# A first cross-attention's key norms, weight folding and mask moved between the steps of a recurrence

## What was changed

Context, Wk and the folding's weights are loaded earlier, on other queues. Inside the recurrence, from step 15 on, TensorE issues one part of a key-norm unit after each step, and after every fourth step one product of the folding; ScalarE squares each head with its accumulator as the sum (eight operations for a unit). The low parts are subtracted on VectorE in steps 10 to 14, and the mask is made in steps 60 to 63. What is left over follows the last step, and the folding stage is gone.

```diff
@@ -155,6 +155,8 @@
         def _(act):
             for dst, src in pairs[1::2]:
                 act.dma_start(dst, src).then_inc(s_needed, 16)
+            for dst, src in urgent:
+                act.dma_start(dst, src).then_inc(s_urgent, 16)
 
...
+        LOW_AT, FILL_FROM, CAP_AT = 10, 15, 60
+        PIECES = [(wk0, wk_high, wk_low, i * 512, (i + 1) * 512) for i in range(2)] +                  [(ctx_in, ctx_high, ctx_low, off(4 * i), off(4 * i + 4) if i < 2 else S) for i in range(3)]
+        BESIDE = (L - FILL_FROM) // 4
         TG = L // 4
         EARLY = (TG - 1) // 2
         xs = x_steps
@@ -211,11 +237,47 @@
                 pe.matmul(pred[:, p, 0:B], k["wrT"][:, :], m[:, 1 - p, :], start=False,
                           stop=True).then_inc(s_pred, 1)
 
+            def norm_product(s, part):
+
+                c = s // 2
+                if s == 0 and part == 0:
+                    pe.wait_ge(s_low, len(PIECES))
+                if part == 0 and s >= 2:
+                    pe.wait_ge(s_sq, s - 1)
+                at, heads = slice(off(c), off(c) + rows(c)), slice(512 * (s % 2), 512 * (s % 2) + 512)
+                left = ctx_low if part == 2 else ctx_high
+                right = wk_low if part == 1 else wk_high
+                m = pe.matmul(knb[0:rows(c), s % 2, :], left[:, at], right[:, heads], start=(part == 0), stop=(part == 2))
+                if part == 2:
+                    m.then_inc(s_kn, 1)
+
+            def fold_product(h):
+
+                j, i = h % 2, h // 2
+                if h == 0:
+                    pe.wait_ge(s_gate, 5)
+                    pe.wait_ge(s_early, 16 * len(early))
+                pe.matmul(zp[:, j + 2 * (i // 4), (i % 4) * D:(i % 4 + 1) * D],
+                          wvT[64 * j:64 * j + 64, i, :], wo[64 * j:64 * j + 64, i, :],
+                          start=True, stop=True).then_inc(s_wvo, 1)
+
             for t in range(1, L):
                 predict(t, t % 2)
+                if t >= FILL_FROM:
+                    s, part = (t - FILL_FROM) // 4, (t - FILL_FROM) % 4
+                    if part < 3:
+                        norm_product(s, part)
+                    elif BESIDE - 16 <= s < BESIDE:
+                        fold_product(s - (BESIDE - 16))
+            for s in range(BESIDE, NS):
+                for part in range(3):
+                    if (s - BESIDE, part) >= (0, (L - FILL_FROM) % 4):
+                        norm_product(s, part)
 
         @block.sync
         def _(sp):
+            for dst, src in early:
+                sp.dma_start(dst, src).then_inc(s_early, 16)
             for dst, src in pairs:
                 sp.dma_start(dst, src).then_inc(s_load, 16)
             sp.wait_ge(s_load, 16 * len(pairs))
@@ -230,6 +292,8 @@
                 pool.tensor_scalar(zg, zg, negkeep[:, 0:1], None, ALU.mult).then_inc(s_late, 1)
                 pool.wait_ge(s_late, 2 * g - 1)
                 pool.tensor_tensor(cg, zg, cg, ALU.mult).then_inc(s_late, 1)
+            pool.wait_ge(s_late, 6)
+            pool.memset(kss[:, :, :], 1.0).then_inc(s_unused, 1)
 
         @block.scalar
         def _(act):
@@ -238,6 +302,30 @@
                 act.wait_ge(s_z, g + 1)
                 act.activation(z[:, g * TG:(g + 1) * TG, :].rearrange("p t b -> p (t b)"),
                                zp[:, g, 0:TG * B], ACT.Sigmoid, bias=k["bg"][:, 0:1]).then_inc(s_gate, 1)
+            for i, (whole, high) in enumerate(((wk0, wk_high), (ctx_in, ctx_high))):
+                act.wait_ge(s_urgent, 32)
+                act.activation(high[:, :], whole[:, :], ACT.Copy).then_inc(s_high, 1)
+            act.wait_ge(s_unused, 1)
+            for s in range(NS):
+                r = rows(s // 2)
+                act.wait_ge(s_kn, s + 1)
+                if s < BESIDE:
+                    for h in range(8):
+                        t = act.activation(sq[s % 2][0:r, h, :], knb[0:r, s % 2, h * HD0:(h + 1) * HD0], ACT.Square,
+                                           accum_out=kss[0:r, s // 2, 8 * (s % 2) + h:8 * (s % 2) + h + 1])
+                    t.then_inc(s_sq, 1)
+                else:
+                    if s >= BESIDE + 2:
+                        act.wait_ge(s_sum, s - BESIDE - 1)
+                    act.activation(sq[s % 2][0:r, :, :].rearrange("p h e -> p (h e)"), knb[0:r, s % 2, :],
+                                   ACT.Square).then_inc(s_sq, 1)
+                if s == BESIDE - 1:
+                    act.wait_ge(s_nw, 2)
+                    act.activation(wkq[:, :, :], wkT[:, :, :], ACT.Copy, scale=norm_w[:, 0:1]).then_inc(s_wkq, 1)
+            act.wait_ge(s_wvo, 16)
+            for bank in range(2):
+                act.activation(wvo[:, 8 * (bank // 2) + bank % 2:8 * (bank // 2) + bank % 2 + 7:2, :],
+                               zp[:, bank, :].rearrange("p (a d) -> p a d", a=4), ACT.Copy).then_inc(s_wvo_evac, 1)
 
         @block.vector
         def _(dve):
@@ -272,7 +360,43 @@
             for t in range(1, L):
                 if t == 2 * EARLY + 1:
                     dve.wait_ge(s_late, 6)
+                mask = k["mask_bias"]
+                if t == CAP_AT:
+                    dve.wait_ge(s_early, 16 * len(early))
+                    dve.tensor_tensor(norm_w[:, :], k["qnw"][:, :], k["knw"][:, :], ALU.mult).then_inc(s_nw, 1)
+                    dve.tensor_tensor(norm_row[:, :], k["qnw_row"][0:SP_MAX, :], k["knw_row"][0:SP_MAX, :],
+                                      ALU.mult).then_inc(s_cap, 1)
+                    dve.tensor_copy(len_f[:, :], k["lens"][:, :]).then_inc(s_cap, 1)
+                if t == CAP_AT + 1:
+                    dve.wait_ge(s_nw, 1)
+                    dve.tensor_scalar(norm_w[:, :], norm_w[:, :], HD0 ** -0.5, None, ALU.mult).then_inc(s_nw, 1)
+                    dve.wait_ge(s_cap, 2)
+                    dve.tensor_reduce(cap[:, :], norm_row[:, :], AX_X, ALU.max, apply_absolute_value=True).then_inc(s_cap, 1)
+                if t == CAP_AT + 2:
+                    dve.wait_ge(s_cap, 3)
+                    dve.tensor_scalar(cap[:, :], cap[:, :], HD0 ** 0.5, None, ALU.mult).then_inc(s_cap, 1)
+                    dve.tensor_tensor(mask[:, :, :], k["row_of"][:, :].unsqueeze(1).to_broadcast([SP_MAX, B, CH]),
+                                      over_heads(len_f[:, :], CH), ALU.is_ge).then_inc(s_mask, 1)
+                if t == CAP_AT + 3:
+                    dve.wait_ge(s_mask, 1)
+                    dve.wait_ge(s_cap, 4)
+                    dve.tensor_scalar(mask[:, :, :], mask[:, :, :], MASKED, cap[:, 0:1], ALU.mult,
+                                      ALU.subtract).then_inc(s_mask, 1)
                 step(t, t % 2)
+                if LOW_AT <= t < LOW_AT + len(PIECES):
+                    whole, high, low, lo, hi = PIECES[t - LOW_AT]
+                    dve.wait_ge(s_high, 1 if whole is wk0 else 2)
+                    dve.tensor_tensor(low[:, lo:hi], whole[:, lo:hi], high[:, lo:hi].bitcast(F32),
+                                      ALU.subtract).then_inc(s_low, 1)
+            for s in range(BESIDE, NS):
+                r = rows(s // 2)
+                dve.wait_ge(s_sq, s + 1)
+                dve.tensor_reduce(kss[0:r, s // 2, 8 * (s % 2):8 * (s % 2) + 8], sq[s % 2][0:r, :, :], AX_X,
+                                  ALU.add).then_inc(s_sum, 1)
+            dve.wait_ge(s_wvo, 16)
+            for bank in range(2, 4):
+                dve.tensor_copy(wvo[:, 8 * (bank // 2) + bank % 2:8 * (bank // 2) + bank % 2 + 7:2, :],
+                                zp[:, bank, :].rearrange("p (a d) -> p a d", a=4)).then_inc(s_wvo_evac, 1)
 
...
-def fold_weights(nc, k, wkT, wvT, wo, wkq, wvo, parts):
...
-def cross_attention_0(nc, k, ctxT_d, ctxN_d, x, xT, wq, wkq, wvo, ctx_in, ctx_high, ctx_low, wk_high, wk_low, ahead):
+def cross_attention_0(nc, k, ctxT_d, ctxN_d, x, xT, wq, wkq, wvo, ctx_in, ctx_high, ctx_low, wk_high, wk_low, kss, ahead):
...
 
-        before = [("q", 1), ("q", 2)] + [("k", s) for s in range(8)] + [("t", 3), ("t", 4)]
-        for s in range(8, NS):
-            before.append(("k", s))
-            if s in (10, 12, 14, 16):
-                before.append(("a", 5 + (s - 10) // 2))
-
...
@@ -700,10 +737,10 @@
 
             def square(j, s):
                 r = rows(s // 2)
-                act.wait_ge(s_kn, NS * j + s + 1)
-                if not (isinstance(j, int) and j == 0 and s < 2):
-                    act.wait_ge(s_ss, NS * j + s - 1)
-                act.activation(sq[0:r, s % 2, :], norm_bank(j, s)[0:r, 0, :], ACT.Square).then_inc(s_sq, 1)
+                act.wait_ge(s_kn, NS * (j - 1) + s + 1)
+                if not (isinstance(j, int) and j == 1 and s < 2):
+                    act.wait_ge(s_ss, NS * (j - 1) + s - 1)
+                act.activation(sq[0:r, s % 2, :], knb[0:r, 0, :], ACT.Square).then_inc(s_sq, 1)
 
...
@@ -737,14 +775,11 @@
                     if prep and s == 21:
                         key_root(b + 1)
 
+            key_root(0)
```

(96 more changed lines are left out.)

## What the kernel has to compute

```python
def step(h, inp):                      # 100 steps, one after the other
    x_t, z_t = inp                     # z = sigmoid(x @ Wg.T + bg)
    pred_x = h @ Wr.T + br
    error = x_t - pred_x
    h_new = decay_factor * h + one_minus * (z_t * error)
    return (h_new, h_new)
...
qh = rms_norm(qh, q_norm_w)            # mean of squares over each head's 64
kh = rms_norm(kh, k_norm_w)
mask = (jnp.arange(s)[None, :] < x_seqlens[:, None])[:, None, None, :]
scores = jnp.einsum('bhld,bhsd->bhls', qh, kh) * (1.0 / np.sqrt(HEAD_DIM))
scores = jnp.where(mask, scores, NEG_INF)
attn = jax.nn.softmax(scores, axis=-1)
o = jnp.einsum('bhls,bhsd->bhld', attn, vh)
return o.transpose(0, 2, 1, 3).reshape(b, l, HEADS * HEAD_DIM) @ Wo
```

## Where the time went without the edit

| what | before |
|---|---|
| median time of 3 runs | 2766.74 us (2765.7 to 2767.26) |
| the profiled execution | 2767.98 us, its span 2765.9 us |
| TensorE busy over the span | 2555.0 us (92%) |
| VectorE, ScalarE busy | 1833.8 us (66%), 1325.3 us (48%) |
| recurrence | about 6.5 to 101.9 us, TensorE clock 0.50 from about 16 us on |
| hidden_to_tokens, norm, projection | about 102.2 to 124.1 us |
| folding stage | about 124.4 to 135.2 us |
| norm ahead of the cross-attention | about 135.5 to 145.7 us |
| cross-attention up to its first score | about 146.0 to 178.95 us |

### Profiler output for the unedited kernel

One profiled execution on the slowest core, in us unless ns is written; L12 is line 12 of the kernel. 1 busy time (PEld: TensorE's weight loads), 2 busy tenths in 40 slices (PEclk: granted clock), 3 DMA queues, 4 the chain that ended last, 5 costly groups with the idle time before them and its releaser, 6 DMA issues. The chain is left out here.

```text
span 2765.9 us, 42264 instructions
## 1 busy us (share of the span) xinstructions
PE 2555.0 (92%) x13388; PEld 1783.9 (64%) x13388; DVE 1833.8 (66%) x3200; ACT 1325.3 (48%) x2152; POOL 977.8 (35%) x579
## 2 busy tenths in 40 slices
PE   8789999999999999999999959869999999998797
PEld 8657777776777777777777748644454454553675
DVE  5767766776677667776777668876766767764212
ACT  0045454544455445544554436414556566565443
POOL 1025455545554555455555622121121121220211
PEclk6589999999999999999999979868999999999798
DMA  3020000000000000000000000023232332330000
GB/s 94 1 89 14 9 22 23 22 1 23 22 23 1 22 23 22 2 22 22 23 11 1 1 0 1 0 76 107 62 86 60 68 86 54 75 75 1 1 0 12
DMA packets 24531, 87.24 MB, mean 32 GB/s; under 512 B 8203, under 2 KB 10696, under 8 KB 23640
## 3 DMA queue, kind: packets, MB, share of 16 engines
q1 hardware_dynamic: 23920, 84.98, 11.8%
q10 hardware_dynamic: 432, 0.07, 0.0%
HBM read 48.61 MB, written 0.82 MB: 18 GB/s over the span
## 5 line engine op out<-in xcount | busy, mean ns | idle before, releaser
L789 POOL TENSOR_TENSOR acc<-acc,p 120x800 f32<-120x800 f32 (+1 forms) x320 | 608.4, 1901 | 576.5 <-ACT p L727 571.0
L641 PE MATMUL pvb<-p,ctxN 120*128 120x400 f32 (+1 forms) x1536 | 582.2, 500 | 6.2 <-issue 5.7
L856 DVE TENSOR_TENSOR p<-ring,krs 120x800 f32<-120x800 f32 (+1 forms) x384 | 379.3, 988 | 219.1 <-PE ring L631 208.9
L706 ACT ACTIVATE sq<-knb 121x512 f32<-121x512 f32 (+1 forms) x372 | 222.4, 598 | 588.8 <-PE knb L564 324.5
L1736 ACT ACTIVATE c_p<-c_ring 120x400 f32<-120x400 f32 (+1 forms) x768 | 344.7, 501 | 270.5 <-PE c_ring L1658 270.5
L727 ACT ACTIVATE p<-p,bias 120x800 f32<-120x800 f32 (+1 forms) x384 | 367.7, 958 | 138.3 <-DVE p L856 137.9
L641 PEld LDWEIGHTS pvb<-p,ctxN 120*128 120x128 f32 (+1 forms) x1536 | 287.6, 189 | 153.5 <-issue 9.9
L1848 DVE TENSOR_REDUCE c_mx<-c_aux 128x1 f32<-128x480 f32 (+3 forms) x624 | 358.4, 647 | 3.8 <-PE c_aux L1640 0.9
L629 PE MATMUL ring<-qp_high,ctx_high 128*120 128x400 f32 (+1 forms) x768 | 346.6, 451 | 4.9 <-DVE p L856 4.9
L1658 PE MATMUL c_ring<-c_qstack,c_kstack 97*120 97x400 f32 (+1 forms) x768 | 251.1, 408 | 23.7 <-ACT c_p L1736 16.1
L631 PE MATMUL ring<-qp_high,ctx_low 128*120 128x400 f32 (+1 forms) x768 | 265.0, 345 | 0.0
(11 more groups left out here) (249 smaller groups left out, 3927.0 us busy)
## 6 DMA issues: line engine op xcount, KB each, us to landing
c_kstack<-c_khigh SPq DMA_DIRECT2D x128, 180.5 KB, 3.8
ctx_in<-in_ctxT SPq DMA_DIRECT2D x16, 722.0 KB, 4.4
c_ctxT<-in_ctxT SPq DMA_DIRECT2D x16, 722.0 KB, 4.1
c_kstack<-c_klow SPq DMA_DIRECT2D x64, 180.5 KB, 3.8
ctxN<-in_ctxN SPq DMA_DIRECT2D x16, 720.0 KB
w_up<-in_w_up SPq DMA_DIRECT2D x2, 2048.0 KB
w_down<-in_w_down SPq DMA_DIRECT2D x1, 2048.0 KB
w_down<-in_w_down SPq DMA_DIRECT2D x1, 1024.0 KB
```

Of the source, the lines that this page charges most:

```text
L641: t = pe.matmul(pvb[:, a, 0:4 * L], ctxN[u][0:rows(c), c, :], p[s % 4][0:rows(c), a * 4 * L:(a + 1) * 4 * L], start=(c == 0), stop=(c == C ...
L789: pool.tensor_tensor(acc[half][0:r, :], acc[half][0:r, :], p[s % 4][0:r, :], ALU.add).then_inc(s_acc, 1)
L856: dve.tensor_tensor(p[s % 4][0:r, :].rearrange("p (a h l) -> p a h l", a=2, h=4), ring[0:r, 2 * (i % 2):2 * (i % 2) + 2, 0:4 * L].rearrang ...
```

## On the chip

Run time went up by 0.75%.

The kernel became slower: 2787.5 us, median of 4 runs (2785.1 to 2789.8), against 2766.68 us, also of 4 runs (2765.7 to 2767.26), before. The ratio is 1.0075, 95% interval 1.0063 to 1.0087. The profiled execution took 2789.8 us, with a span of 2787.8 us against 2765.9.

A forecast was written before the change was run, and what follows sets the result against it. The prediction took the recurrence to be bound by a loop of small dependent steps with almost no free TensorE slot. Its terms, +30.5 + 3 + 6 + 1.5 - 11 - 10 with 0.5 for early loads, gave about +20 us: 2787 us, range 2766 to 2801.

The forecast's parts named there:

- 63 key-norm products between the steps: Recurrence, after L211 and before the next L209: 512-column products delay the loop, 0.43 us each, about 26 us.
- 16 folding products between the steps: Recurrence, between its steps: each folding product takes 0.30 us, two passes each, about 4.5 us in all.
- subtractions on VectorE: VectorE: the five subtractions add about 3 us, the mask almost nothing.
- start delayed by the early loads: Two early loads share the queues with x_steps and cost 0.5 us.
- work after the last step: After the recurrence: three remaining units, their squares and sums and the copies of wvo add about 6 us.
- the folding stage gone: Between L327's end and the next norm's start at 135.54: the folding stage goes, saving 11.1 us.
- the attention's opening, to the first score: Attention's opening: first score near 169 instead of 178.95, 10 us earlier, some 1.5 us given back to the lower clock.
- The clock stays low: Recurrence: clock expected to stay low (0.50 in a similar later stretch), filled steps lasting about 1.3 us.
- rival of a lifted clock: Recurrence: filler lifts the clock, filler products take about 0.23 us, steps about 0.8; kernel near 2745 us; faster overall 0.16.

## Afterwards

### Why the prediction was right, and where a step of it was off

The main cause: at the lower clock the recurrence's loop had almost no free time on TensorE (busy 29.92 of 30 us before), so each product put between two steps lengthened the recurrence, a key-norm product by 0.38 us, nearly the 0.43 us that it takes from start to start, and a folding product by 0.79 us, more than twice the 0.30 us that it takes in a stream of its own kind. With all these products moved behind the last step, and their squares then made whole, the last step ended at 104.4 us instead of 139.4, and the kernel took 2770.29 us instead of 2787.5. Against the kernel before, the change paid 37.5 us up to the end of the last step, 35.0 of them for the products between the steps, and 6.1 us after it. It got back 19.5 us: 11.6 us where the folding stage is gone and 7.9 us in the opening of the attention.

The prediction said 2787 us, and the measured median is 2787.5. That is closer than its terms were:

| term | forecast, us | measured, us |
|---|---|---|
| 63 key-norm products between the steps | +26 | +24.0 (63 x 0.38) |
| 16 folding products between the steps | +4.5 | +12.6 (16 x 0.79) |
| subtractions on VectorE | +3 | +1.1 |
| start delayed by the early loads | +0.5 | +0.6 |
| work after the last step | +6 | +6.1 |
| the folding stage gone | -11 | -11.6 |
| the attention's opening, to the first score | -8.5 | -6.9 |
| from the first score to the first exponential | not named | -1.0 |

- *The key-norm products cost their own 0.43 us.* Right, and slightly less: an empty step took 0.89 us, one with such a product 1.27; the weight load that follows starts 0.14 us into the long product. With two of them in each of 32 steps, such a step took 1.69 us, 0.80 more than an empty one, and the kernel 2790.58 us, so the cost goes with the number of products. The Trainium skill, "TensorE: Matmul & The Clock Gate", section "Back-to-back issue gap", gives a gap of N/1.2 ns at the lower clock; for 512 columns that is an estimated 427 ns. The trace agrees: behind the last step of the changed kernel, at a granted clock of 0.50, two such products stand 0.43 us apart (139.37 and 139.80).
- *The clock stays low.* Right: the granted clock was 0.50 from 28 to 139 us, though TensorE showed no idle time, and still 0.50 where two key-norm products stood in each of 32 steps. The rival of a lifted clock, priced at about 2745 us, did not come.
- *A folding product costs 0.30 us, as back to back.* This step failed: the term was mis-sized, 4.5 us against 12.6. A step with one took 1.68 us, 0.79 more than empty. These products fill 64 of the 128 rows and stood between products of 128; back to back, in the old stage, their neighbours had the same height. When they were given 128 rows, with twice the data, the step fell to 1.28 us and the kernel from 2787.5 to 2782.6. So the height, not the size, makes up half of the cost of 0.79 us; the other half, 0.39 us, is still more than 0.30, and no run shows why. The load of the next step's weights started 0.36 us after the full-height product, and 0.72 us after the half-height one, after an idle time of 0.22 us. The Trainium skill, "TensorEngine Tiling (Array Packing)", section "Key Properties", says that changing the tiling mode drains TensorE; that fits these rows, which show the late load, though not the drain itself. With the folding products alone moved behind the last step, that step ended 12.5 us earlier and the kernel took 2775.7 us.
- *The subtractions of the low parts add 3 us.* Too much: the five steps took 5.5 us (22.15 to 27.67) instead of 4.5. Beside unfilled steps VectorE's operations of 0.65 us partly fell into its own waiting time.
- *The folding stage gives 11 us.* Right: 11.6 us. The stretch that the prediction measured for it, from the end of the last addition of the projection (124.11) to the norm at 135.54, is 11.4 us and not 11.1.
- *The opening gives 10 us and loses 1.5 to the clock.* Too much by 1.6 us in the sum: to the first score the stretch became 6.9 us shorter, not 8.5. The reason given for the clock's share, that TensorE arrives there at the lower clock, was wrong: it reached the opening at the lower clock before the change too (0.50 from 135.5 to 146 us); there the key-norm products followed, and the clock was 0.85 on average up to the first score. Without them it was 0.50, also in the kernel with all filler behind the last step (0.50 from 162 to 190 us), and a group of four absorbing products took 1.70 us instead of about 0.94. Four of these groups lie on the chain of queries: 3.0 us. The reciprocal of the key roots (1.35 us) now comes ahead of the copy of the first queries and held the second query product back by another 0.7 us.

That the sum came within 0.5 us was luck, since misses of opposite signs met: the folding products were forecast 8.1 us too cheap and the other terms together, up to the first exponential, 3.7 us too dear. The measured terms add up to 24.9 us, 0.8 more than the 24.1 us by which the first exponential came later, and 2.2 us by which the rest of the span came out shorter are not explained; without these the kernel would have been slower than forecast.

The work taken from the opening had been cheap where it stood. The 24 units were spread over 29 us of the opening (150.1 to 178.7), yet removing them let the first score come only 6.9 us sooner, since the chain of queries, root, turns and absorbs was there anyway and they had filled its gaps, and since 3.7 us went to the lower clock and the reciprocal.

### What to carry to other kernels

A loop of small dependent products can be without free time on TensorE even though its columns are few: look at the start-to-start time of its products, and at whether one step's products leave a gap, before filling it. Work that already fills the gaps of another chain is worth only what that chain becomes shorter without it, and it may be what keeps the clock up there. Cost a filler product by the place where it will stand, not by its time in a stream of its own kind, and see whether it can have its neighbours' height.

### What the runs showed of the hardware that was not expected

At the lower clock a float32 product of 128 columns that fills 64 of the 128 rows lengthened a step of full-height products by 0.79 us, one that fills all 128 rows by 0.39 us in the same place; among its own kind the half-height one took 0.30 us. TensorE, without idle time by the profile, with a 512-column product every 1.27 us, and with two of them every 1.69 us, stayed at a granted clock of 0.50 for the whole stretch; with the same products back to back behind the recurrence, from 104.4 us on, the granted clock was 0.56 on average from 104 to 110 us and 1.00 from 110 to 134. ScalarE's accumulator sums were harmless here: eight squares of 64 columns with eight reads took 1.7 us for a unit, off the path.
